# Linear attention: layer norm of the next half earlier, a landing buffer, and the state product in column tiles

## The chip, the cores and the metric

The kernel is one program on one core of a Trainium2 chip. The metric is the device time of one execution in microseconds (us). A run of the kernel is compared by the median of its executions.

## What is computed

The input `x` has 8 sequences of 1024 tokens of 256 numbers. Four residual steps follow each other, each on the layer norm of what the one before left: softmax attention, a gated feed-forward layer, a decaying linear attention, and the same feed-forward layer again. The change lies in the third:

```python
q = _phi((x @ W_Q.T).reshape(b, t, H, DK))        # H = 8 heads, DK = 64
k = _phi((x @ W_K.T).reshape(b, t, H, DK))        # _phi(u) = elu(u) + 1
v = (x @ W_V.T).reshape(b, t, H, DK)
gamma = jax.nn.sigmoid(decay_log)
def step(carry, inp):
    S, z = carry
    qt, kt, vt = inp
    S = g4 * S + jnp.einsum('bhi,bhj->bhij', kt, vt)
    z = g3 * z + kt
    num = jnp.einsum('bhij,bhi->bhj', S, qt)
    den = jnp.sum(z * qt, axis=-1, keepdims=True) + EPS
    return ((S, z), num / den)
gate = jax.nn.sigmoid(x @ W_g_w.T + W_g_b).reshape(b, t, H, DK)
y = (outputs * gate).reshape(b, t, H * DK)
return y @ W_O.T
```

## The kernel before, in words

`linear_attention_phase` goes through the 8 sequences (`b`), each in two halves of 512 tokens, each half in four chunks of 128 tokens; `ch` is the chunk in the sequence (0 to 7), `c` the chunk in the half (0 to 3). The first and the last sequence are written out, and the six between are one hardware loop on every engine (`run_batches`, L1339). Each engine runs its own list in the order of the code; semaphores (`Signal`) tie the lists together.

**TensorE, one half.** Twelve projections to q, k and gate (L323, 128x512 outputs, six matmuls each), with two output projections of the half before among them. Then the scores and key transposes of chunk c=0, the first projection to v (L332), the denominators (L1686) and three more projections to v. Then the chunks. With short names that the text uses from here on, chunk c is

- **Sc**, the masked scores of chunk c+1 (L1675, `scores`), for c < 3;
- at c=0 only, the spread of the inverse denominators over 64 rows (L1700, `spread`);
- **V**, values of the own chunk (L1716, `outputs`): eight products with a stationary operand of 128x64, a moving one of 128x128, each written to the upper or the lower 64 partitions;
- **E**, values of earlier chunks through the state S (L1721, `outputs`), absent for ch=0; it waits for `s_done`;
- **St**, the chunk's addition to the state (L1731, `state`): four products 128x128 by 128x128, of which only the two diagonal 64x64 blocks are used; absent for ch=7;
- **O**, the output projection of chunk ch-2 (L1742, twelve matmuls of 256 columns), for c >= 2;
- **K**, the key transposes of chunk c+1 (L1663, `keys`), absent at c=3 and at ch=6.

**VectorE (DVE).** `phi_item` (L1494) finishes each q and k projection and so frees its PSUM bank: projection 11, the last of the gate, waits for phi item 7. Between the items stand the key sums (L1511), their products with q (L1520) and the statistics of the next half's layer norm (L132). After item 7 and the remaining sums come the aggregation of the statistics (L140), the masks on the scores of the first chunk (**AD**, L1504, two per chunk), the scaled keys (**ks**, L1499), the inverse (L1525, L1527), the normalisation (L156) and a transpose in 32x32 squares (L256, `dve_blocks`). In a chunk: AD of chunk c+1, at c=0 the four `gate_scale` (L1533), `gated` of chunk ch-1 (L1557), **upd**, the update of S (L1546, L1548), the residual (L1563), and ks of chunk c+1. `update_state` is two instructions of 64 rows.

**GpSimd (POOL).** `decayed_state` (L1425) multiplies S by its decay once E has read it; `gated_low` (L1431) makes the low part of the gated values, which O needs; `pool_low` (L281) makes the low part of the next half's transposed input.

**ScalarE (ACT)** makes the high parts (L1449 of the gated values, L276 of the input). **SyncE (SP)** moves the 32x32 squares with 16 DMAs (`sp_move`, L271), which start when the half's projections are all done, because they land in the buffer of the low part (`ln_xl`), which the projections read.

Of the kernel before, what the change touches and what calls it, by code (L numbers as in the profile page):

```python
# [21 lines left out]
P = 128  # L22
# [200 lines left out]
class Turned:  # L223
# [54 lines left out]
    def pool_low(self, pool, unit, par, raw=None):  # L278
        hi, lo = self.parts[par]
        pool.wait_ge(self.hi_done.sem, self.hi_done.at(unit, 1))  # L280
        self.nc.gpsimd.tensor_tensor(lo[:], self.landing(par, raw), hi[:].bitcast(F32),  # L281
                                     ALU.subtract).then_inc(self.lo_done.sem, 1)

    def pe_wait(self, pe, unit):

# [983 lines left out]
def linear_attention_phase(nc, block, env, io, front, following, signals, ff2_signals):  # L1269
# [6 lines left out]
    with ExitStack() as ctx:  # L1276
# [19 lines left out]

        yg = stage[:, STAGE - NP * P:STAGE].rearrange("p (j t) -> p j t", j=NP)
        yg_hi, yg_lo = sb("yg_hi", [P, NP, P], F32R), sb("yg_lo", [P, NP, P], F32R)
        head_sum, z_last = sb("head_sum", [P, SUM + 3 * DUP]), sb("z_last", [P, NP])

        NC = TB
# [27 lines left out]
        def next_of(b, half, last):  # L1329
# [2 lines left out]
                return front, b * NHALF + half + 1  # L1332
            return following, 0

        w_o_raw = stage[:, KT * LB_COLS:KT * LB_COLS + NP * M].rearrange("p (k m) -> p k m", k=NP)

        def run_batches(eng, turn):
# [5 lines left out]
        @block.sync  # L1343
        def _(sp):
            sp.wait_ge(*env["ff1_down_end"])
            sp.dma_start(dist, io["dist"]).then_inc(const_loaded, 16)
            sp.wait_ge(env["lin_lo"], LIN_PIECES)
            sp.wait_ge(prep_wo, 2)
            load_ff_weights(sp, env, io)

            def turn(b, first, last):
                for half in range(NHALF):
                    nfront, n = next_of(b, half, last)
                    wait_alone(sp, proj_ready.sem, proj_ready.at(b, NITEM * (half + 1)), front.sp_passed)
                    nfront.sp_move(sp, n, 0)

            run_batches(sp, turn)

        @block.gpsimd
        def _(pool):  # L1360
            def turn(b, first, last):
                for half in range(NHALF):
                    if half > 0 or not first:
                        gated_low(b, UT * half - 1)
                    if first and half == 0:
                        pool.wait_ge(decays, 1)
                    for j in range(NP):
                        pool.wait_ge(phi_done.sem, phi_done.at(b, 2 * NP * half + 2 * j + 1))
                        nc.gpsimd.tensor_tensor(qsT[:, j, :].rearrange("p (c t) -> p c t", t=P),  # L1369
                                                qT[:, j, :].rearrange("p (c t) -> p c t", t=P),  # L1370
                                                Gq[:, j, :].unsqueeze(1).to_broadcast([P, UT, P]),
                                                ALU.mult).then_inc(qs_done.sem, 1)
                    nfront, n = next_of(b, half, last)
                    nfront.ln.pool_rstd(pool, n)
                    for c in range(UT):
                        decayed_state(b, UT * half + c)
                        if last and half == NHALF - 1 and c == 0:
                            following.ln.pool_rstd(pool, 1)
                        if c > 0:
                            gated_low(b, UT * half + c - 1)  # L1380
                        if c == 2:
                            nfront.pool_low(pool, n, 0)
                        if last and half == NHALF - 1 and c < 2:
                            ff2_high(c)
                        if last and half == NHALF - 1 and c == 3:
                            ff2_high(2)
                    if first and half == NHALF - 1:
                        ff_float()
                if last:
                    following.ln.pool_rstd(pool, 2)  # L1390
                    gated_low(b, TB - 1)
# [44 lines left out]
        def _(act):  # L1436
# [14 lines left out]
            def turn(b, first, last):  # L1451
                for half in range(NHALF):
# [23 lines left out]
                    for c in range(UT - 1):  # L1476
                        gated_high(b, UT * half + c)
                        if c == 0:
                            nfront, n = next_of(b, half, last)
                            nfront.act_high(act, n, 0)  # L1480
                if last:
                    gated_high(b, TB - 1)

# [3 lines left out]
        def _(dve):  # L1487
# [77 lines left out]
            def turn(b, first, last):  # L1565
                for half in range(NHALF):
# [5 lines left out]
                    for it in range(2 * NP):  # L1572
# [9 lines left out]
                                sums_by_query(b, half, j)  # L1582
                        if it >= UT - 1 and it < 2 * UT - 1:
                            nln.dve_tile_stats(dve, nturn, [it - (UT - 1)])
                        if rest and it in (2, 5):
                            residual(b, c0 - 2 + it // 5)
                    nln.dve_aggregate(dve, nturn)
                    if first and half == 0:
                        dve.wait_ge(decays, 2)
                        nc.vector.tensor_tensor(D[:], D[:], dist[:, 1, :].unsqueeze(1).to_broadcast([P, HB, P]),  # L1590
# [4 lines left out]
                    decayed_scores(b, c0, 1)  # L1595
                    scaled_keys(b, c0)
                    inverse(b, half)
                    nln.dve_normalise(dve, nturn)
                    nfront.dve_blocks(dve, nturn, (front, b * NHALF + half))
                    for c in range(UT):  # L1600
                        ch = c0 + c
                        if c + 1 < UT:
# [3 lines left out]
                            gate_scale(b, half)  # L1606
                        if c >= 1:
                            gated(b, ch - 1)
                        if ch + 1 < NC:
                            update_state(b, ch)  # L1610
                        if c >= 2:
                            residual(b, ch - 2)
                        if c + 1 < UT and ch + 2 < NC:
                            scaled_keys(b, ch + 1)
                        if last and half == NHALF - 1:
                            if c == 0:
                                following.ln.dve_stats(dve, 1)
# [12 lines left out]
        def tensor(pe):  # L1630
# [71 lines left out]
                                                    start=True, stop=True)  # L1702
                last.then_inc(spread_ready.sem, 1)

            def outputs(b, half, c):

                ch = UT * half + c
                bank = PS[:, OUT_BANK[ch % 2], :]
# [5 lines left out]
                for j in range(NP):  # L1714
                    for r in range(2):
                        last = nc.tensor.matmul(bank[r * DK:(r + 1) * DK, j * P:(j + 1) * P], v[:, c, 2 * j + r, :],  # L1716
                                                AD[:, ch % 2, r, j, :], start=j == 0, stop=ch == 0, skip_group_check=True)
                if ch > 0:
                    pe.wait_ge(s_done.sem, s_done.at(b, ch))
                    for j in range(NP):  # L1720
                        last = nc.tensor.matmul(bank[:, j * P:(j + 1) * P], S[:, j, :], qsT[:, j, c * P:(c + 1) * P],  # L1721
                                                start=False, stop=True, skip_group_check=True)
                last.then_inc(o_ready.sem, 1)

            def state(b, half, c):
                ch = UT * half + c
                pe.wait_ge(ks_done.sem, ks_done.at(b, ch + 1))
                if ch == 0:
                    pe.wait_ge(s_done.sem, s_done.at(b, 0))
                for j in range(NP):  # L1730
                    last = nc.tensor.matmul(PS[:, ST_BANK, j * P:(j + 1) * P],  # L1731
                                            ks[:, 2 * j:2 * j + 2, :].rearrange("p h d -> p (h d)"),
                                            v[:, c, 2 * j:2 * j + 2, :].rearrange("p h d -> p (h d)"), start=True, stop=True)
                last.then_inc(st_ready.sem, 1)

            def out_projection(b, ch):
# [8 lines left out]
            def turn(b, first, last):  # L1745
                for half in range(NHALF):
# [21 lines left out]
                    for c in range(UT):  # L1768
# [3 lines left out]
                        if c == 0:  # L1772
                            pe.wait_ge(v_done.sem, v_done.at(b, c0 + UT))
                            pe.wait_ge(qs_done.sem, qs_done.at(b, NP * (half + 1)))
                            spread(b, half)
                        outputs(b, half, c)
                        if ch + 1 < NC:
                            state(b, half, c)
                        if c >= 2:
                            out_projection(b, ch - 2)  # L1780
                        if c + 1 < UT and ch + 2 < NC:
# [103 lines left out]
```

## Time and profile before

| what | value |
|---|---|
| time, median of 3 runs | 1893.97 us (1893.68 to 1898.6) |
| the profiled execution's own time | 1895.06 us |
| its span | 1893.3 us |
| TensorE matmul busy | 1850.9 us, 98% of the span |
| VectorE, ScalarE, GpSimd busy | 71%, 47%, 31% |
| granted TensorE clock, mean over the span | 0.995 |
| chain that ended last, by engine | PE 83%, DVE 5%, POOL 4%, issue 3%, ACT 2% |
| linear attention, sequences 1 to 8 | about 830 to 1610 us from the span's start |
| one pass of the hardware loop | 99.5 us (low parts L281 at 1106.88 and 1206.40) |
| in the half of the rows: scores Sc of chunk 0, spread, start | 1240.47, 1241.56 us |
| in the half before: O of the last chunk, start | 1206.49 us |

[...] "issue" as a releaser means that the profile shows nothing that the engine waited for.

### The profile page before, as it was taken

Reading aid. Unit: us, or ns where it says so; the run is one execution under the profiler, and the core shown is the slowest. Engines: PE = TensorE matmul, PEld = TensorE weight load, DVE = VectorE, ACT = ScalarE, POOL = GpSimd, SP = SyncE. Lnnn points to the kernel's source line nnn. Section 1 sums busy time; section 2 is a strip of 40 time slices with the busy share of each in tenths; the row PEclk is TensorE's granted clock in tenths of the full one; section 3 lists DMA queues with packets and bytes.
Section 4 is the critical chain, followed back from the end, with each engine's and each line's share of the span. In section 5 each row is a group of like instructions: output and inputs, shape, how many; then the busy total and the mean of one; then the engine's idle time right before and its main releaser. Section 6 shows DMA issues by size and latency. Waiting matters only on the chain.

```text
span 1893.3 us, 38759 instructions
## 1 busy us (share of the span) xinstructions
PE 1850.9 (98%) x13633; PEld 1567.4 (83%) x13633; DVE 1350.0 (71%) x2679; ACT 881.4 (47%) x1717; POOL 589.5 (31%) x525
## 2 busy tenths in 40 slices
PE   8999999999999999999999999999999999999998
PEld 7888888888888888878887878888888887888887
DVE  6566566556668888787776767676767777878885
ACT  6656656665654444453333333333333333444443
POOL 5313203321332232233433333333333334522211
PEclk9999999999999999999999999999999999999999
DMA  7100000000022122220000000000000001222322
GB/s 245 42 1 0 0 0 0 0 0 0 12 69 40 29 30 33 30 64 13 10 13 9 12 13 12 13 12 13 12 13 12 12 12 18 39 62 63 65 56 57
DMA packets 230678, 53.98 MB, mean 29 GB/s; under 512 B 209696, under 2 KB 228768, under 8 KB 230176
## 3 DMA queue, kind: packets, MB, share of 16 engines
q1 hardware_dynamic: 229296, 49.53, 12.9%
q10 hardware_dynamic: 1264, 2.76, 0.4%
q8 instruction: 88, 1.44, 0.3%
q14 instruction: 30, 0.25, 0.0%
HBM read 18.69 MB, written 8.39 MB: 14 GB/s over the span
## 4 chain that ended last, share of the span: by engine, by line
PE 83%; DVE 5%; POOL 4%; issue 3%; ACT 2%; SPq 2%; DMA 1%; DVEq 0%; ACTq 0%; POOLq 0%
PE PS L1204 17%; PE PS L323 14%; PE PS L1213 9%; PE PS L332 7%; PE PS L862 7%; PE PS L833 6%; PE PS L1742 3%; PE PS L1675 3%; PE PS L851 3%; PE PS L1716 3%; PE PS L1721 3%; PE PS L1731 2%; PE PS L873 2%; SPq L271 2%; PE PS L1663 1%
## 5 line engine op out<-in xcount | busy, mean ns | idle before, releaser
L323 PE MATMUL PS<-ln_xh,lin_w 128*128 128x512 f32 x768 | 254.5, 401 | 17.9 <-issue 12.1
L1136 ACT ACTIVATE ff_silu<-PS 128x512 f32<-128x512 f32 x192 | 114.4, 597 | 234.6 <-PE PS L1204 206.5
L1171 DVE SCALAR_TENSOR_TENSOR ff_h<-PS,ff_silu 128x512 f32<-128x512 f32 x192 | 131.2, 684 | 110.7 <-PE PS L1204 94.0
L323 PEld LDWEIGHTS PS<-ln_xh,lin_w 128*128 128x128 f32 x768 | 147.2, 192 | 57.1 <-issue 14.0
L569 POOL TENSOR_TENSOR qk<-qk,swapped 64x128 f32<-64x128 f32 (+2 forms) x96 | 96.8, 1008 | 240.6 <-DVE swapped L713 234.8
L1155 DVE TENSOR_TENSOR ff_h_lo<-ff_h,ff_h_hi 128x512 fp32r<-128x512 f32 x192 | 164.9, 859 | 0.4
L862 PE MATMUL PS<-probT,v_a 128*128 128x128 f32 x1152 | 153.3, 278 | 0.0
L323 PE MATMUL PS<-ln_xl,lin_w 128*128 128x512 f32 x384 | 152.5, 397 | 0.0
L862 PEld LDWEIGHTS PS<-probT,v_a 128*128 128x128 f32 x1152 | 139.5, 192 | 14.3 <-ACT probT L633 7.4
L833 PE MATMUL PS<-qk 128*128 128x512 f32 (+3 forms) x384 | 145.2, 489 | 1.2 <-POOL qk L569 1.1
L723 DVE TENSOR_REDUCE neg_max<-PS 128x1 f32<-128x256 f32 (+7 forms) x128 | 95.7, 752 | 62.4 <-PE PS L836 61.0
L167 POOL TENSOR_SCALAR ln_var_eps<-ln_mean_var 128x4 f32<-128x4 f32 x64 | 15.4, 241 | 400.3 <-DVE ln_mean_var L140 400.3
L1449 ACT ACTIVATE lin_yg_hi<-stage 128x512 fp32r<-128x512 f32 x64 | 40.4, 631 | 213.3 <-DVE stage L1557 134.3
L1122 ACT ACTIVATE ff_h_hi<-ff_h 128x512 fp32r<-128x512 f32 x192 | 119.5, 622 | 5.9 <-DVE ff_h L1171 5.9
L1425 POOL TENSOR_TENSOR lin_state<-lin_state,lin_decay_c 128x512 f32<-128x512 f32 x48 | 50.0, 1041 | 229.4 <-PE PS L1721 229.4
L1369 POOL TENSOR_TENSOR lin_qsT<-lin_qT,lin_decay_q 128x512 f32<-128x512 f32 x64 | 99.3, 1567 | 66.1 <-DVE lin_qT L1494 56.1
L1431 POOL TENSOR_TENSOR lin_yg_lo<-stage,lin_yg_hi 128x512 fp32r<-128x512 f32 x64 | 81.9, 1279 | 118.9 <-ACT lin_yg_hi L1449 118.9
L1464 ACT ACTIVATE ln_xn<-PS 128x512 f32<-128x512 f32 x128 | 76.5, 598 | 80.2 <-PE PS L323 71.6
L623 ACT ACTIVATE prob<-PS,neg_max 128x256 f32<-128x256 f32 (+7 forms) x128 | 94.4, 738 | 14.0 <-DVE neg_max L723 10.5
L1213 PE MATMUL PS<-lin_w,ff_h_hi 128*128 128x256 f32 x384 | 97.6, 287 | 2.8 <-issue 2.0
L1213 PE MATMUL PS<-ff_w_hi,ff_h_hi 128*128 128x256 f32 x384 | 97.8, 288 | 1.8 <-issue 1.6
L640 ACT ACTIVATE oT_hi<-PS 128x128 fp32r<-128x128 f32 x128 | 35.5, 277 | 135.1 <-PE PS L862 134.1
(191 smaller groups left out, 5348.8 us busy)
## 6 DMA issues: line engine op xcount, KB each, us to landing
ff_raw<-ln_xn SPq DMA_DIRECT2D x464, 32.0 KB, 2.0
ln_xl<-ln_xn SPq DMA_DIRECT2D x288, 32.0 KB, 2.0
out_x<-X SPq DMA_DIRECT2D x15, 512.0 KB, 2.9
X<-in_x SPq DMA_DIRECT2D x7, 1024.0 KB, 5.3
stage<-in_w_lin SPq DMA_DIRECT2D x1, 2048.0 KB, 8.3
stage<-in_w_gate SPq DMA_DIRECT2D x2, 768.0 KB, 7.3
stage<-in_w_up SPq DMA_DIRECT2D x2, 768.0 KB, 8.8
stage<-in_w_down SPq DMA_DIRECT2D x2, 768.0 KB, 10.2
```

The source lines that it names most:

```text
L323: last = nc.tensor.matmul(out, w, x, start=n == 0, stop=n == len(terms) - 1)
L332: last = nc.tensor.matmul(out, x[:, at], w, start=n == 0, stop=n == len(terms) - 1)
L569: done = nc.gpsimd.tensor_tensor(to, to, swapped[rows, 2 * half + s, some], ALU.add)
L833: last = nc.tensor.matmul(bank[:, 0:w], qk[:, 0, h, i * P:(i + 1) * P], qk[:, 1, h, c:c + w], start=True, stop=not diag)
L862: last = nc.tensor.matmul(O, V[:, j, h * DA:(h + 1) * DA], probT[:, n % 2, j, :], start=j == 0, stop=j == i)
L1122: nc.scalar.activation(h_hi[:, slot(par, f), :], h[:, f % 2, :], ACT.Copy).then_inc(hi_done.sem, 1)
L1136: nc.scalar.activation(silu[:, f % NB_GU, :], PS[:, f % NB_GU, :], ACT.Silu, scale=W_SCALE).then_inc(silu_done.sem, 1)
L1155: nc.vector.tensor_tensor(h_lo[:, slot(par, f), :], h[:, f % 2, :], h_hi[:, slot(par, f), :].bitcast(F32), ALU.subtract).then_inc(lo_done. ...
L1171: nc.vector.scalar_tensor_tensor(h[:, f % 2, :], PS[:, NB_GU + f % NB_GU, :], W_SCALE, silu[:, f % NB_GU, :], ALU.mult, ALU.mult).then_inc ...
L1204: ins = nc.tensor.matmul(PS[:, bank, :], w, x, start=n == 0, stop=n == len(parts) - 1)
L1213: ins = nc.tensor.matmul(Y[:, t // 2, (t % 2) * M:(t % 2 + 1) * M], a[:, slot(par, f), t * P:(t + 1) * P], w[:, f % NF, :], start=f == 0 a ...
L1369: nc.gpsimd.tensor_tensor(qsT[:, j, :].rearrange("p (c t) -> p c t", t=P), qT[:, j, :].rearrange("p (c t) -> p c t", t=P), Gq[:, j, :].uns ...
```

## The change

In the linear attention alone (the last line concerns a scratch area that is made smaller to make room for the new buffer):

```diff
+        landing = sb("landing", [P, KT, UN])
...
+        def landing_of(nfront):
+            return landing[:] if nfront is front else None
...
@@ SyncE @@
                     nfront, n = next_of(b, half, last)
-                    wait_alone(sp, proj_ready.sem, proj_ready.at(b, NITEM * (half + 1)), front.sp_passed)
-                    nfront.sp_move(sp, n, 0)
+                    if nfront is not front:
+                        wait_alone(sp, proj_ready.sem, proj_ready.at(b, NITEM * (half + 1)), front.sp_passed)
+                    nfront.sp_move(sp, n, 0, landing_of(nfront))
@@ GpSimd @@
+                        if c == 2:
+                            nfront.pool_low_part(pool, n, 0, 0, landing_of(nfront))
                         if c > 0:
                             gated_low(b, UT * half + c - 1)
                         if c == 2:
-                            nfront.pool_low(pool, n, 0)
+                            nfront.pool_low_part(pool, n, 0, 1, landing_of(nfront))
@@ ScalarE @@
-                            nfront.act_high(act, n, 0)
+                            nfront.act_high(act, n, 0, landing_of(nfront))
@@ VectorE @@
                         if it >= UT - 1 and it < 2 * UT - 1:
                             nln.dve_tile_stats(dve, nturn, [it - (UT - 1)])
+                        if it == 2 * UT - 2:
+                            nln.dve_aggregate(dve, nturn)
...
-                    nln.dve_aggregate(dve, nturn)
+                    nln.dve_normalise(dve, nturn)
+                    nfront.dve_blocks(dve, nturn, (front, b * NHALF + half))
...
                     inverse(b, half)
-                    nln.dve_normalise(dve, nturn)
-                    nfront.dve_blocks(dve, nturn, (front, b * NHALF + half))
...
                             gated(b, ch - 1)
+                        if c + 1 < UT and ch + 2 < NC:
+                            scaled_keys(b, ch + 1)
                         if ch + 1 < NC:
                             update_state(b, ch)
                         if c >= 2:
                             residual(b, ch - 2)
-                        if c + 1 < UT and ch + 2 < NC:
-                            scaled_keys(b, ch + 1)
@@ TensorE @@
             def state(b, half, c):
                 ch = UT * half + c
                 pe.wait_ge(ks_done.sem, ks_done.at(b, ch + 1))
-                if ch == 0:
-                    pe.wait_ge(s_done.sem, s_done.at(b, 0))
+                pe.wait_ge(s_done.sem, s_done.at(b, ch))
                 for j in range(NP):
-                    last = nc.tensor.matmul(PS[:, ST_BANK, j * P:(j + 1) * P],
-                                            ks[:, 2 * j:2 * j + 2, :].rearrange("p h d -> p (h d)"),
-                                            v[:, c, 2 * j:2 * j + 2, :].rearrange("p h d -> p (h d)"), start=True, stop=True)
+                    for r in range(2):
+                        at = j * P + r * DK
+                        last = nc.tensor.matmul(PS[r * DK:(r + 1) * DK, ST_BANK, at:at + DK], ks[:, 2 * j + r, :],
+                                                v[:, c, 2 * j + r, :], start=True, stop=True)
...
-                        outputs(b, half, c)
+                        chunk_values(b, half, c)
                         if ch + 1 < NC:
                             state(b, half, c)
+                        earlier_values(b, half, c)
...
-    nc = bacc.Bacc("TRN2", target_bir_lowering=False, num_devices=1)
+    nc = bacc.Bacc("TRN2", target_bir_lowering=False, num_devices=1, dynamic_dma_scratch_size=8192)
```

`pool_low_part` is `pool_low` for one of two pieces of 512 columns; the second piece gives the signal.

TensorE's order in chunks c=1 and c=2 of a first half. L1675 is Sc, L1716 is V, L1721 is E, L1731 is St and L1663 is K. Before:

```order
L1675 MATMUL PS<-lin_qT,lin_kT 128x128 x8
L1716 MATMUL PS<-lin_AD,lin_v 64x128 x8
L1721 MATMUL PS<-lin_qsT,lin_state 128x128 x4
L1731 MATMUL PS<-lin_v,lin_ks 128x128 x4
L1663 MATMUL PS<-ident,lin_kT 128x128 x4
```

After, where the same places of the code have the lines L1693, L1734, L1746, L1757 and L1681:

```order
L1693 MATMUL PS<-lin_qT,lin_kT 128x128 x8
L1734 MATMUL PS<-lin_AD,lin_v 64x128 x8
L1757 MATMUL PS<-lin_v,lin_ks 64x64 x8
L1746 MATMUL PS<-lin_qsT,lin_state 128x128 x4
L1681 MATMUL PS<-ident,lin_kT 128x128 x4
```

St stands ahead of E, right behind V, and is eight products of 64x64 in place of four of 128x128.

VectorE's order around phi items 6 and 7 of a first half. Before (L1494 is the phi item, L1511 and L1520 are the key sums and their products with q):

```order
L1494 SCALAR_TENSOR_TENSOR lin_qT<-PS,ln_xn 128x512
L1518 COPY lin_z_last<-lin_zq 128x1
L1520 TENSOR_TENSOR lin_zq<-lin_zq,lin_qT 128x512
L132 BN_STATS ln_stats<-X 128x6
L1494 SCALAR_TENSOR_TENSOR lin_kT<-PS,ln_xn 128x512
L1511 SCALAR_TENSOR_TENSOR lin_AD<-lin_tmp_a,lin_kT 128x512 x2
```

After (the same places have the lines L1511, L1535, L1537 and L1528):

```order
L1511 SCALAR_TENSOR_TENSOR lin_qT<-PS,ln_xn 128x512
L1535 COPY lin_z_last<-lin_zq 128x1
L1537 TENSOR_TENSOR lin_zq<-lin_zq,lin_qT 128x512
L132 BN_STATS ln_stats<-X 128x6
L140 BN_AGGR ln_mean_var<-ln_stats 128x2 x4
L1511 SCALAR_TENSOR_TENSOR lin_kT<-PS,ln_xn 128x512
L1528 SCALAR_TENSOR_TENSOR lin_AD<-lin_tmp_a,lin_kT 128x512 x2
```

The aggregation L140 has moved ahead of phi item 7, for which projection 11 waits.

VectorE's order behind the sums, up to the first updates of S, in the first half of the first sequence (L1590, the causal mask put on the decay table, stands only there). L1504 is AD, L1499 ks, L1546 upd. Before:

```order
L1520 TENSOR_TENSOR lin_AD<-lin_AD,lin_qT 128x512
L140 BN_AGGR ln_mean_var<-ln_stats 128x2 x4
L1590 TENSOR_TENSOR lin_decay<-lin_decay,lin_AD 128x1024
L1504 TENSOR_TENSOR lin_AD<-PS,lin_decay 128x512 x2
L1499 TENSOR_TENSOR lin_ks<-PS,lin_decay_k 128x512
L1525 TENSOR_SCALAR lin_zq<-PS 128x128
L1527 RECIPROCAL lin_zq<-lin_zq 128x128
L156 TENSOR_SCALAR ln_xn<-X,ln_mean_var,ln_rstd 128x8x32 x4
L256 STREAM_TRANSPOSE ln_xn<-ln_xn 128x1024
L1504 TENSOR_TENSOR lin_AD<-PS,lin_decay 128x512 x2
L1533 SCALAR_TENSOR_TENSOR lin_gate<-lin_gate,PS 128x512 x4
L1546 COPY lin_state<-PS 64x4x64 x2
```

After (L1537 for L1520, L1610 for L1590, L1521 is AD, L1516 ks, L1563 upd):

```order
L1537 TENSOR_TENSOR lin_AD<-lin_AD,lin_qT 128x512
L156 TENSOR_SCALAR ln_xn<-X,ln_mean_var,ln_rstd 128x8x32 x4
L256 STREAM_TRANSPOSE ln_xn<-ln_xn 128x1024
L1610 TENSOR_TENSOR lin_decay<-lin_decay,lin_AD 128x1024
L1521 TENSOR_TENSOR lin_AD<-PS,lin_decay 128x512 x2
L1516 TENSOR_TENSOR lin_ks<-PS,lin_decay_k 128x512
L1542 TENSOR_SCALAR lin_zq<-PS 128x128
L1544 RECIPROCAL lin_zq<-lin_zq 128x128
L1521 TENSOR_TENSOR lin_AD<-PS,lin_decay 128x512 x2
L1550 SCALAR_TENSOR_TENSOR lin_gate<-lin_gate,PS 128x512 x4
L1516 TENSOR_TENSOR lin_ks<-PS,lin_decay_k 128x512
L1563 COPY lin_state<-PS 64x4x64 x2
```

The normalisation and the transpose now stand ahead of the first masks (AD), and ks of the next chunk ahead of upd. Later chunks of the half show the same exchange of ks and upd.

## Rows read from the trace of the kernel before

**Rows 1.** Timeline, TensorE, chunks of a first half: start us, us, engine, line, operation

```profile
1242.69 1.09 PE L1716 MATMUL PS<-lin_AD,lin_v 128*64 128x128 f32 x16
1243.72 1.16 PE L1731 MATMUL PS<-lin_v,lin_ks 128*128 128x128 f32 x8
1244.71 0.60 PE L1663 MATMUL PS<-ident,lin_kT 128*128 128x128 f32 x4
1245.24 1.16 PE L1675 MATMUL PS<-lin_qT,lin_kT 64*128 64x128 f32 x16
1246.33 1.09 PE L1716 MATMUL PS<-lin_AD,lin_v 128*64 128x128 f32 x16
1247.36 1.16 PE L1721 MATMUL PS<-lin_qsT,lin_state 128*128 128x128 f32 x8
1248.35 1.06 PE L1731 MATMUL PS<-lin_v,lin_ks 128*128 128x128 f32 x8
1249.25 0.60 PE L1663 MATMUL PS<-ident,lin_kT 128*128 128x128 f32 x4
...
1255.21 0.60 PE L1663 MATMUL PS<-ident,lin_kT 128*128 128x128 f32 x4
1255.74 1.09 PE L1716 MATMUL PS<-lin_AD,lin_v 128*64 128x128 f32 x16
...
1257.76 1.06 PE L1731 MATMUL PS<-lin_v,lin_ks 128*128 128x128 f32 x8
1258.57 0.36 PE L1742 MATMUL PS<-lin_w_o_hi,lin_yg_hi 128*128 128x256 f32 x1
...
1260.08 0.40 PE L323 MATMUL PS<-ln_xh,lin_w 128*128 128x512 f32 x1
```

**Rows 2.** Timeline, VectorE, chunks of the same half

```profile
1242.88 2.48 DVE L1533 SCALAR_TENSOR_TENSOR lin_gate<-lin_gate,PS 128x512 f32<-128x512 f32 x4
1245.28 0.85 DVE L1546 COPY lin_state<-PS 64x256 f32<-64x256 f32 x2
...
1249.67 0.86 DVE L1548 TENSOR_TENSOR lin_state<-PS,lin_state 64x256 f32<-64x256 f32 x2 [1.03 <-POOL lin_state L1425]
...
1255.87 0.68 DVE L1499 TENSOR_TENSOR lin_ks<-PS,lin_decay_k 128x512 f32<-128x512 f32 x1
```

**Rows 3.** Timeline, GpSimd, end of a second half and the same first half

```profile
1205.16 1.27 POOL L1431 TENSOR_TENSOR lin_yg_lo<-stage,lin_yg_hi 128x512 fp32r<-128x512 f32 x1 [2.00 <-ACT lin_yg_hi L1449]
...
1248.60 1.04 POOL L1425 TENSOR_TENSOR lin_state<-lin_state,lin_decay_c 128x512 f32<-128x512 f32 x1 [12.56 <-PE PS L1721]
...
1257.40 2.38 POOL L281 TENSOR_TENSOR ln_xl<-ln_xl,ln_xh 128x1024 fp32r<-128x1024 f32 x1
```

**Rows 4.** Timeline, VectorE, phi item 7 of a second and of a first half, and its followers

```profile
1177.86 0.67 DVE L1494 SCALAR_TENSOR_TENSOR lin_kT<-PS,ln_xn 128x512 f32<-128x512 f32 x1
...
1229.73 0.67 DVE L1494 SCALAR_TENSOR_TENSOR lin_kT<-PS,ln_xn 128x512 f32<-128x512 f32 x1
...
1234.13 0.37 DVE L140 BATCH_NORM_AGGREGATE ln_mean_var<-ln_stats 128x2 f32<-128x6 f32 x4
...
1236.58 0.95 DVE L1527 RECIPROCAL lin_zq<-lin_zq 128x128 f32<-128x128 f32 x1
1237.45 1.28 DVE L156 TENSOR_SCALAR ln_xn<-X,ln_mean_var,ln_rstd 128x256 f32 x4
1238.88 1.25 DVE L256 STREAM_TRANSPOSE ln_xn<-ln_xn 128x1024 f32<-128x1024 f32 x1
```

**Rows 5.** Timeline, TensorE, projection 11 of those two halves, and the loop's jump between

```profile
1178.34 0.74 PE L323 MATMUL PS<-ln_xh,lin_w 128*128 128x512 f32 x2
...
1210.45 0.61 PE L323 MATMUL PS<-ln_xh,lin_w 128*128 128x512 f32 x1 [2.28 <-issue]
...
1230.46 0.50 PE L323 MATMUL PS<-ln_xh,lin_w 128*128 128x512 f32 x1 [0.25 <-DVE lin_kT L1494]
```

**Rows 6.** Windows, behind that jump: stretch, busy us of PE, PEld, DVE, ACT, POOL, granted clock

```profile
1210.50:1214.00 3.50, 3.50 (x9) 2.72 (x10) 0.56 (x1) 0.65 (x2) 0.00 (x0) 0.53 0.02 5
```

More of the change, by code:

```diff
@@ L282, in pool_low, with pool_low_part @@
                                      ALU.subtract).then_inc(self.lo_done.sem, 1)
+    def pool_low_part(self, pool, unit, par, k, raw=None):
+        hi, lo = self.parts[par]
+        if k == 0:
+            pool.wait_ge(self.hi_done.sem, self.hi_done.at(unit, 1))
+        ins = self.nc.gpsimd.tensor_tensor(lo[:, k, :], self.landing(par, raw)[:, k, :], hi[:, k, :].bitcast(F32), ALU.subtract)
+        if k == KT - 1:
+            ins.then_inc(self.lo_done.sem, 1)
     def pe_wait(self, pe, unit):
@@ L1703, in spread, with chunk_values @@
                 last.then_inc(spread_ready.sem, 1)
-            def outputs(b, half, c):
+            def chunk_values(b, half, c):
                 ch = UT * half + c
@@ L1717, in outputs, with earlier_values @@
                                                 AD[:, ch % 2, r, j, :], start=j == 0, stop=ch == 0, skip_group_check=True)
+                if ch == 0:
+                    last.then_inc(o_ready.sem, 1)
+            def earlier_values(b, half, c):
+                ch = UT * half + c
+                bank = PS[:, OUT_BANK[ch % 2], :]
                 if ch > 0:
@@ L1722, in outputs @@
                                                 start=False, stop=True, skip_group_check=True)
-                last.then_inc(o_ready.sem, 1)
+                    last.then_inc(o_ready.sem, 1)
             def state(b, half, c):
```

## The prediction

> **What bounds the kernel now.** The page comes first: TensorE has work in 98% of the span and makes up 83% of the chain that ended last, so the question is always what TensorE waits for, or how long its own stretches take. Next the timeline of TensorE over one half, read by starts [rows 1]: from V of chunk 0 to the first projection of the next half (1242.69 to 1260.08) the stretches follow without a gap, and the engines beside it have pauses. So in the chunks only two things count: the length of TensorE's stretches, and whether a shorter stretch uncovers another engine. Then VectorE and GpSimd in the same half [rows 2, 3], for how near they are to being uncovered; then the one place in the projections where TensorE does wait for VectorE [rows 4, 5]; last the jump of the hardware loop [rows 5, 6].
>
> **State product in column tiles.** Now St is 8 records in 0.90 us (1248.35 to 1249.25), 0.112 us each for a stream of 128 columns and a load of 128 [rows 1]. V is 16 records of the same 128 columns, on two column tiles, in 1.03 us (1246.33 to 1247.36): eight pairs at 0.112 are 0.90, so the two tiles run at the same time, and 0.13 goes to the change of shape before E. The new St has the shape of V with half the columns in the stream and half in each load. Bounds for a pair: 0.056 if load and stream both halve and overlap as in V, 0.112 if they follow each other. I take 0.056, since V is the nearest row: its loads are as small as the new ones, and it shows no time for them. V, St and the change of shape, which now comes once and behind St, are then 0.90 + 8 x 0.056 + 0.13 = 1.48 us, with some start-up 1.5, against 1.03 + 0.90 = 1.93 (at chunk 0 1.03 + 0.99, by the starts of V, St and K). That is 0.42 a chunk, and 0.5 at chunk 0: 6 x 0.42 + 0.5 = **3.0 us a sequence** on TensorE alone.
>
> [...]
>
> **St waits for the state of the chunk before.** E waited for `s_done`, with St behind it; now St waits itself, directly after V. The chain from E's start is 1.24 us to the decay on POOL (1247.36 to 1248.60), 1.04 for it [rows 3], 0.86 for upd, which starts as it ends [rows 2], and some 0.06 to TensorE: 3.2 us. TensorE has E 1.0, K 0.53, Sc 1.09 and V 0.9 ahead of the next St: 3.5 us [rows 1]. It holds, with 0.3 to spare (before, St stood between too and it was 4.5 us).
>
> **ks ahead of upd.** ks(c+1) needs K(c+1), and upd(c) now queues behind it, and behind upd the next AD. At chunk 1 of a first half ks starts when the four `gate_scale` end, where upd started before (1245.28), so upd ends at 1246.1 + 0.7 = 1246.8. TensorE reaches St at 1242.69 + 1.5 (V, St) + 0.53 (K) + 1.09 (Sc) + 0.93 (V) = 1246.7: a wait of about 0.1. In chunks with Sc between, the 1.09 of Sc covers ks. At chunk 3 of a first half nothing does: there is no Sc. From K's start 1255.21, ks started 0.66 later, at 1255.87 [rows 2]; then ks 0.62, upd 0.86 and 0.06 put St at 2.2 behind K's start. TensorE is there at 0.53 + 0.93 = 1.46. **A wait of 0.75 us**, once a sequence. Before, upd(2) was long done there.
>
> **Low part in pieces, landing buffer.** The low part took 2.38 us in one [rows 3]; two pieces are 1.2 each, by the 1.27 of `gated_low` with the same 512 columns. The first stands between the decay and `gated_low` and lies in a pause of 2.00 us on POOL [rows 3] in which it waits for ACT. In the second half TensorE already waits 0.2 us for `gated_low` ahead of its last O (POOL ends at 1206.43); as V and E between two O's don't shrink, this stays, 0.1 us more at most. The second piece ends some 2 us before TensorE turns to the next half; in one piece, 0.3 us ahead of 1260.08 now, it would have become a wait, so the pieces protect the gain and add none. The DMAs may start when the transpose ends, 4 us earlier: nobody waits for them but ACT, whose pause costs nothing.
>
> **Normalisation and transpose ahead of AD.** They take 1.28 and about 1.4 with the gap (1237.45 to 1240.13, 2.7 us) and now delay AD, ks and the inverse by that: the inverse ends at 1237.53 + 2.7 = 1240.2, less the 0.3 of L140, which left [rows 4]. The spread, its user, starts at 1241.56, by the table of the profile before. Hidden by 1.6 us (1241.56 less 1239.9); without that cover it would be up to 2.7 x 16 halves.
>
> **Aggregation ahead of phi item 7.** Projection 11 waits for phi item 7. In the first half TensorE resumes at 1230.46 with 0.25 idle on the page's count, and phi 7 ends at 1230.40: critical. In the second half phi 7 ends at 1178.53, and the records at 1178.34 show a second one at about 1178.58: no wait, and no slack [rows 4, 5]. The aggregation is 0.37 us in its rows and now also waits for statistics just written. Bounds: 0 (if VectorE finds slack) and 0.45 a half; I take 0.4, as both places have none: **0.8 us a sequence lost**.
>
> **The loop's jump.** TensorE stands 2.28 us for no reason that the profile shows [rows 5]; this is the jump itself, which stands behind five of the eight sequences, and no edit touches it. [...]
>
> **Sum.** 3.0 - 0.75 - 0.1 (chunk 1 and the O) - 0.8 = 1.35 us a sequence, times 8 = 10.8 us. The profiled execution, 1895.06 us (1.8 over its span), becomes 1884.3; it stood 1.1 above the median of 1893.97, so the median becomes **1883.2**.
>
> **Rivals.**
> *The aggregation is free.* If phi 7 has slack or VectorE absorbs it, 6.4 us come back: 1877. For it: VectorE has pauses in the projections; against: none at this place.
> *Loads and streams of a pair follow each other* (slower). Then St's pairs take 0.112, V and St together 1.93, and nothing is saved but the 0.1 at chunk 0; the waits at chunk 3 and O (0.8) and the aggregation (0.8) stay: 1.5 us a sequence lost, 12 us: 1906. It decides from a pair of about 0.08 us on, where the 3.0 has shrunk to the 1.65 of the losses. [...] For it: no row has two column tiles with less than 128 columns in the stream; against: V.
> *The state's chain is uncovered in every chunk.* It has 0.3 us to spare at three places a sequence (St of chunks 2, 5 and 6). If it is 0.65 longer than the rows say, because upd stands behind ks and AD, 3 x 0.35 x 8 = 8.4 us go: 1892, no change.
> *The change does nothing it says.* The landing buffer and the pieces are of this kind, and the sum gives them nothing.
>
> **How the numbers follow.** Forecast 0.47, aggregation free 0.18, chain uncovered 0.15, loads in line 0.15, the rest (clock behind the jumps, something unseen) 0.05. The forecast's own range is 1878 to 1889: pair from 0.05 to 0.075 us, and half of the clock's effect. The whole range leaves out the far half of the slow case and the lowest of the fast one: 1874 to 1899. A measurement of this kernel tells 0.3%, 5.7 us, from no change: faster is below 1888.3 (nine tenths of the forecast, all of the first rival) 0.62, within 0.22, slower 0.16.
>
> **What would show it.** St in the timeline at 16 records in about 0.6 us up to E, V 0.9 before it; at 1.0 us the slow case holds. TensorE idle before St of chunk 3 by 0.75 us, released by VectorE's upd, and before St of chunks 2, 5, 6 not at all. Projection 11 resuming 0.4 us later against projection 10 than before, in both halves. The distance of two low parts one loop pass apart 98.2 in place of 99.5 us. The prediction is wrong if the sequence shortens by over 2 us or grows.

## The result, and the profile after

The changed kernel takes 1886.25 us (median of five, 1884.87 to 1887.98), the kernel before, run beside it, 1897.82: ratio 0.9947 (95% interval 0.9931 to 0.9962). The forecast was 0.9943. Six more runs of the same kernel give 1885.75, ratio 0.9941 (0.9929 to 0.9953). The profiled execution took 1887.98 us, its span is 1886.2.

The page of the changed kernel, busy time and the chain that ended last:

```profile
PE 1829.4 (97%) x14081; PEld 1548.4 (82%) x14081; DVE 1355.4 (72%) x2679; ACT 881.6 (47%) x1717; POOL 605.5 (32%) x541
...
PE 80%; DVE 8%; issue 5%; POOL 3%; ACT 2%; SPq 1%; DMA 1%; DVEq 0%; ACTq 0%; POOLq 0%
```

TensorE's busy time is 21.5 us less, although St has twice as many records now, and VectorE's share of the chain grew from 5% to 8%: part of what TensorE saved became waiting for VectorE. The timeline of TensorE in the first half that corresponds to [rows 1] and [rows 5]:

```profile
1227.87 0.50 PE L332 MATMUL PS<-ln_xh,lin_w 128*128 128x512 f32 x1 [0.76 <-DVE lin_kT L1511]
...
1246.44 1.16 PE L1693 MATMUL PS<-lin_qT,lin_kT 64*128 64x128 f32 x16
1247.54 1.09 PE L1734 MATMUL PS<-lin_AD,lin_v 128*64 128x128 f32 x16
1248.46 0.64 PE L1757 MATMUL PS<-lin_v,lin_ks 128*64 128x64 f32 x16
1249.03 1.16 PE L1746 MATMUL PS<-lin_qsT,lin_state 128*128 128x128 f32 x8
1249.94 0.36 PE L1767 MATMUL PS<-lin_w_o_hi,lin_yg_hi 128*128 128x256 f32 x1
...
1251.45 0.60 PE L1681 MATMUL PS<-ident,lin_kT 128*128 128x128 f32 x4
1251.98 1.09 PE L1734 MATMUL PS<-lin_AD,lin_v 128*64 128x128 f32 x16
1253.69 0.69 PE L1757 MATMUL PS<-lin_v,lin_ks 128*64 128x64 f32 x16 [0.61 <-DVE lin_state L1565]
1254.30 1.16 PE L1746 MATMUL PS<-lin_qsT,lin_state 128*128 128x128 f32 x8
1255.21 0.36 PE L1767 MATMUL PS<-lin_w_o_hi,lin_yg_hi 128*128 128x256 f32 x1
```

Read by starts, since the records overlap (V's is 1.09 us long, and St's starts 0.92 behind its start): V 0.92 us (1247.54 to 1248.46) and St 0.57 (to 1249.03), together 1.49 in place of 1.93. At chunk 3, V to St is 1.71, so 0.79 of waiting, released by upd. Projection 11 waits 0.76 in place of 0.25. VectorE at these two places (compare [rows 4] and [rows 2]), ahead of them its aggregation in the second half before:

```profile
1175.35 0.38 DVE L140 BATCH_NORM_AGGREGATE ln_mean_var<-ln_stats 128x2 f32<-128x6 f32 x4 [0.15 <-DVE ln_stats L132]
...
1226.30 0.41 DVE L132 BATCH_NORM_STATS2 ln_stats<-X 128x6 f32 x1
1226.86 0.38 DVE L140 BATCH_NORM_AGGREGATE ln_mean_var<-ln_stats 128x2 f32<-128x6 f32 x4
1227.15 0.66 DVE L1511 SCALAR_TENSOR_TENSOR lin_kT<-PS,ln_xn 128x512 f32<-128x512 f32 x1
...
1252.08 0.69 DVE L1516 TENSOR_TENSOR lin_ks<-PS,lin_decay_k 128x512 f32<-128x512 f32 x1 [2.07 <-PE PS L1681]
1252.69 0.85 DVE L1565 TENSOR_TENSOR lin_state<-PS,lin_state 64x256 f32<-64x256 f32 x2
```

The aggregation starts 0.56 us behind the start of the statistics, whose record is 0.41 long. It waits 0.15 us for what they write, as the first row says, and phi item 7 stands behind both. At chunk 3, upd waits for nothing but ks, and ks for K.

The totals stand in the groups of TensorE (busy us, mean ns, idle us before them and its releasers). Before:

```profile
L323 PE MATMUL PS<-ln_xh,lin_w 128*128 128x512 f32 x768 | 254.5, 401 | 17.9 <-issue 12.1 <-DVE lin_kT L1494 2.6 <-POOL ln_xl L281 2.0
L1742 PE MATMUL PS<-lin_w_o_hi,lin_yg_hi 128*128 128x256 f32 x256 | 75.7, 296 | 2.3 <-POOL lin_yg_lo L1431 2.2
L1721 PE MATMUL PS<-lin_qsT,lin_state 128*128 128x128 f32 x448 | 64.9, 288 | 2.2 <-DVE lin_state L1548 2.2
```

After:

```profile
L332 PE MATMUL PS<-ln_xh,lin_w 128*128 128x512 f32 x768 | 254.2, 399 | 22.6 <-issue 11.8 <-DVE lin_kT L1511 9.7 <-DVE lin_qT L1511 1.1
L1767 PE MATMUL PS<-lin_w_o_hi,lin_yg_hi 128*128 128x256 f32 x256 | 75.1, 294 | 3.8 <-POOL lin_yg_lo L1448 3.1
L1757 PE MATMUL PS<-lin_v,lin_ks 128*64 128x64 f32 x896 | 36.4, 223 | 7.1 <-DVE lin_state L1565 7.1
```

Two waits grew: for phi item 7 (2.6 to 9.7 us) and for the state (2.2 to 7.1). One went: the 2.0 for the low part L281, at the three turns to the next half that have no jump and where GpSimd was late: inside the first sequence, from the first to the second, and from the seventh to the eighth. The turn to the feed-forward part behind the eighth had such a wait too (0.65 us, in another group), and it went as well.

### The profile page after: what moved, and what is told of

Read it like the earlier page. It is cut to its first block, busy times and chain, and to the rows that moved or that the text cites. A ratio compares the mean times of both kernels' runs of the same rounds, so it can differ in the third digit from the quotient of the medians.

```text
span 1886.2 us, 39692 instructions
## 1 busy us (share of the span) xinstructions
PE 1829.4 (97%) x14081; PEld 1548.4 (82%) x14081; DVE 1355.4 (72%) x2679; ACT 881.6 (47%) x1717; POOL 605.5 (32%) x541
## 4 chain that ended last, share of the span: by engine, by line
PE 80%; DVE 8%; issue 5%; POOL 3%; ACT 2%; SPq 1%; DMA 1%; DVEq 0%; ACTq 0%; POOLq 0%
PE PS L1213 17%; PE PS L332 10%; PE PS L1222 9%; PE PS L341 7%; PE PS L871 7%; PE PS L842 6%; PE PS L1693 4%; PE PS L860 3%; PE PS L1767 3%; PE PS L1746 3%; PE PS L1734 2%; PE PS L882 2%; DVE lin_zq L1528 2%; PE PS L1757 1%; SPq L271 1%
## 5 line engine op out<-in xcount | busy, mean ns | idle before, releaser
L1384 POOL TENSOR_TENSOR lin_qsT<-lin_qT,lin_decay_q 128x512 f32<-128x512 f32 x64 | 98.8, 1560 | 66.1 <-DVE lin_qT L1511 56.1
L1521 DVE TENSOR_TENSOR lin_AD<-PS,lin_decay 128x512 f32<-128x512 f32 x128 | 81.8, 680 | 30.5 <-PE PS L1693 29.5
L156 DVE TENSOR_SCALAR ln_xn<-X,ln_mean_var,ln_rstd 128x256 f32 (+1 forms) x256 | 98.8, 449 | 2.2 <-POOL ln_rstd L170 2.2
```

The source lines that it names most:

```text
L156: last = nc.vector.tensor_scalar(out, x, self.mean_var[:, t, 0:1], self.rstd[:, t:t + 1], ALU.subtract, ALU.mult)
```

## The experiments

**The changed kernel again**, without an edit, as the measure for the others.

> The changed kernel again, as the control of this call. Theory (state product cheaper, aggregation dearer): ratio 0.994 to 0.996 to the kernel before; the rival that the gain is drift between chips: nearer to 1.

1885.75 us (1883.7 to 1887.13). The profiled execution took 1883.7 us, the lowest of the six. In its profile the first projections behind the turns from the first to the fifteenth lie 680.1 us apart (864.77 to 1544.87), in the kernel before 691.2 (864.56 to 1555.74): the whole gain lies in the linear attention. In the profiled execution shown above the first of these projections began at 868.39; the 3.6 us lost ahead of it are not seen here, so they are the scatter of single executions.

**Aggregation behind phi item 7.**

```diff
-                        if it == 2 * UT - 2:
-                            nln.dve_aggregate(dve, nturn)
@@ right behind phi_item(b, half, it) @@
+                        if it == 2 * NP - 1:
+                            nln.dve_aggregate(dve, nturn)
```

> The changed kernel with the aggregation directly behind phi item 7 in place of ahead of it. Theory (projection 11 waits for phi 7, so the aggregation ahead of it costs its own length on TensorE): the stretch of projections 6 to 11 falls back from 9.0 and 9.3 us to 8.5 and 8.8, 0.5 us a half, 16 halves: 8 us less than the control. Rival (the lost half microsecond comes from GpSimd's or ScalarE's work at that time): the stretch stays, and the time stays with the control.

1874.71 us, ratio 0.9881 (0.9864 to 0.9897), 11 us less than the changed kernel. Its group of TensorE, and VectorE's timeline:

```profile
L332 PE MATMUL PS<-ln_xh,lin_w 128*128 128x512 f32 x768 | 251.6, 397 | 14.9 <-issue 11.0 <-DVE lin_kT L1511 2.7 <-DVE lin_qT L1511 1.1
```

```profile
1220.98 0.67 DVE L1511 SCALAR_TENSOR_TENSOR lin_kT<-PS,ln_xn 128x512 f32<-128x512 f32 x1
1221.57 0.36 DVE L140 BATCH_NORM_AGGREGATE ln_mean_var<-ln_stats 128x2 f32<-128x6 f32 x4
```

The wait is back at 2.7: one place in the order costs 7.0 us of waiting, 0.44 a half, and by the starts from projection 6 on 0.51 a half, 8.2 us in all. The two profiled executions, 1875.66 and 1883.7 us, lie 8.0 apart, so the place explains that difference; the medians lie 3 us further apart, and no run tells what these are. Phi 7 starts at 1220.98, as the record of the statistics before it ends (1220.64 + 0.41 = 1221.05), and the aggregation, 0.93 us behind their start, shows no wait for them.

**Scaled keys of the last chunk behind upd.**

```diff
-                        if c + 1 < UT and ch + 2 < NC:
+                        if c + 1 < UT - 1 and ch + 2 < NC:
                             scaled_keys(b, ch + 1)
                         if ch + 1 < NC:
                             update_state(b, ch)
+                        if c + 1 == UT - 1 and ch + 2 < NC:
+                            scaled_keys(b, ch + 1)
```

> The changed kernel with the scaled keys of chunk 3 and 7 behind the state's update again, those of the other chunks ahead of it. Theory (the wait of 0.8 us ahead of the state product of chunk 3 comes from ks, then upd, behind K): V of chunk 3 goes from 1.7 us back to about 0.95, 0.75 us a sequence, 6 us less than the control. Rival (the wait is for S itself, by E, POOL's decay and upd): the wait stays at 0.7 us or more.

1876.34 us, ratio 0.9889 (0.9874 to 0.9904), 9.4 less than the changed kernel. The group of TensorE shows 4.9 as waiting that went (7.1 to 2.2), the starts 0.72 a sequence, 5.8 in all (at chunk 3 V 0.99 in place of 1.71):

```profile
1246.25 1.09 PE L1736 MATMUL PS<-lin_AD,lin_v 128*64 128x128 f32 x16
1247.24 0.69 PE L1759 MATMUL PS<-lin_v,lin_ks 128*64 128x64 f32 x16
```

```profile
L1759 PE MATMUL PS<-lin_v,lin_ks 128*64 128x64 f32 x896 | 36.8, 225 | 2.2 <-DVE lin_state L1565 2.2
```

The mechanism holds: the two profiled executions, 1877.82 and 1883.7 us, lie 5.9 apart, and it explains 5.8. The 3.6 us by which the medians lie further apart are not seen in these profiles, and their cause stays open.

**State product on the full array**, in the new place.

```diff
-                    for r in range(2):
-                        at = j * P + r * DK
-                        last = nc.tensor.matmul(PS[r * DK:(r + 1) * DK, ST_BANK, at:at + DK], ks[:, 2 * j + r, :],
-                                                v[:, c, 2 * j + r, :], start=True, stop=True)
+                    last = nc.tensor.matmul(PS[:, ST_BANK, j * P:(j + 1) * P],
+                                            ks[:, 2 * j:2 * j + 2, :].rearrange("p h d -> p (h d)"),
+                                            v[:, c, 2 * j:2 * j + 2, :].rearrange("p h d -> p (h d)"), start=True, stop=True)
```

> The changed kernel with the state product as four products of 128x128 again, its place and all else as changed. Theory (the column tiles are the gain): V and St together take 1.9 us in place of 1.5, 2.5 to 3.0 us more a sequence, 20 to 24 us over the control, and so about 12 us slower than the kernel before. Rival (the gain is the earlier layer norm and the landing buffer): within 3 us of the control.

1906.92 us, ratio 1.0053 (1.004 to 1.0065): slower than before, 21.2 over the changed kernel. Timeline, TensorE, chunk 2 of the same half:

```profile
1254.70 1.09 PE L1734 MATMUL PS<-lin_AD,lin_v 128*64 128x128 f32 x16
1255.72 1.16 PE L1755 MATMUL PS<-lin_v,lin_ks 128*128 128x128 f32 x8
1256.72 1.06 PE L1746 MATMUL PS<-lin_qsT,lin_state 128*128 128x128 f32 x8
```

V 1.02 and St 1.00 again. Without the tiles, the rest of the change costs more than it gives, 9.7 us against the kernel before.

**The tiles alone**, in the kernel before: the same edit the other way round, at L1731, behind E.

> The kernel before with the state product as eight products of 64x64 in two column tiles, in its old place behind E, and nothing else. Theory: a pair takes 0.056 us, so St falls from 0.90 to about 0.6, less a second change of shape (E to St and St to what follows) of 0.1 each; about 0.2 us a chunk, 1.4 a sequence on TensorE; but the low part, which ended 0.3 us ahead of TensorE's turn to the second half, now ends behind it and takes back 0.5 a sequence: 5 to 8 us faster than before, ratio 0.996 to 0.997. Rival (a state product in the old place costs no second change of shape): 2.1 a sequence or more, 12 us. Rival (nothing from tiles alone, only from the place behind V): same as before.

1888.87 us, ratio 0.9961 (0.9948 to 0.9974). Timeline, TensorE:

```profile
1246.49 1.16 PE L1721 MATMUL PS<-lin_qsT,lin_state 128*128 128x128 f32 x8
1247.58 0.69 PE L1733 MATMUL PS<-lin_v,lin_ks 128*64 128x64 f32 x16
```

St takes 0.6 here too, but E takes 1.09 in place of 1.00 [rows 1] and K 0.59 in place of 0.53: the shape changes twice more, about 0.1 each time. The place behind V is what saves this. The wait for the low part that I expected in every sequence, 0.5 us, shows in two of the eight first halves, 0.4 and 0.7 us.

**No landing buffer.** SyncE waits for the half's projections again.

```diff
-            return landing[:] if nfront is front else None
+            return None
...
-                    if nfront is not front:
-                        wait_alone(sp, proj_ready.sem, proj_ready.at(b, NITEM * (half + 1)), front.sp_passed)
+                    wait_alone(sp, proj_ready.sem, proj_ready.at(b, NITEM * (half + 1)), front.sp_passed)
```

> The changed kernel without the landing buffer: the squares land in the buffer of the low part again and the DMAs wait for the end of the projections, all else as changed. Theory (the landing buffer buys nothing by itself as long as the high part is made before GpSimd's first piece in chunk 2): ACT makes the high part at about 14 to 15 us behind the first Sc and GpSimd's first piece waits for it by 1 to 2 us, behind it the low part of the gated values and the O that needs it: 0 to 1 us a sequence, so 0 to 8 us slower than the control. Rival (the early DMAs are worth much): over 8 us slower. Rival (they disturb the weight and stream reads of TensorE): faster than the control.

1891.3 us, ratio 0.9972 (0.996 to 0.9983): some 5.5 us over the changed kernel. Its waits of TensorE from 820 to 1560 us (total, times, longest), then ScalarE and GpSimd at the end of a second half:

```profile
PE PS L1766 <- POOL lin_yg_lo L1447: 5.8, 8, 1.6
```

```profile
1001.02 1.06 ACT L276 ACTIVATE ln_xh<-ln_xl 128x1024 fp32r<-128x1024 f32 x1 [4.57 <-DMA ln_xl<-ln_xn]
```

```profile
1002.16 1.27 POOL L289 TENSOR_TENSOR ln_xl<-ln_xl,ln_xh 128x512 fp32r<-128x512 f32 x1 [0.97 <-ACT ln_xh L276]
1003.39 1.26 POOL L1447 TENSOR_TENSOR lin_yg_lo<-stage,lin_yg_hi 128x512 fp32r<-128x512 f32 x1
```

Here the high part starts 5.2 us behind ScalarE's instruction before it (995.82); in the changed kernel, run again, it is 1.25 (996.48 to 997.73), some 4 us sooner. Without the buffer the transfer lands so late that the first piece, which stands ahead of `gated_low`, waits for it and holds `gated_low` back, and the last O with it. In the group of all O's, the idle time is 9.0 us against 3.8. So the buffer protects against a wait that the pieces bring. No run takes both out of the changed kernel.

**Low part in one**, behind `gated_low`, with the buffer.

```diff
-                        if c == 2:
-                            nfront.pool_low_part(pool, n, 0, 0, landing_of(nfront))
...
-                            nfront.pool_low_part(pool, n, 0, 1, landing_of(nfront))
+                            nfront.pool_low(pool, n, 0, landing_of(nfront))
```

> The changed kernel with the low part in one piece of 1024 columns behind the low part of the gated values in chunk 2, as before, the landing buffer kept. Theory: the one piece ends at about the time of the second of two, ahead of TensorE's turn by 1 us or more, since with the landing buffer its inputs are early: within 2 us of the control. Rival (the pieces protect the gain, as the prediction said): TensorE waits for the low part at the turns, 0.5 us or more a sequence, 4 us or more.

1894.72 us, ratio 0.9989 (0.998 to 0.9998): 9 us over the changed kernel, and my expectation fell. The wait for the low part accounts for little: 1.4 us at two turns, and 0.8 at the turn to the feed-forward part. Most of the rest lies at four of the five jumps. Its waits of TensorE from 820 to 1560 us:

```profile
PE PS L332 <- DVE stage L1572: 14.6, 4, 3.9
...
PE PS L332 <- issue: 2.4, 1, 2.4
PE PS L332 <- POOL ln_xl L281: 1.4, 2, 0.7
```

Those of the changed kernel, run again:

```profile
PE PS L332 <- issue: 11.1, 5, 2.4
```

The four long ones carry the name of a VectorE instruction that ended 0.6 to 1.0 us before the projection started (1206.31 against 1207.28 at the jump shown in the last section), while the branch record ran until 1207.01: the engine stands in the jump. 14.6 + 2.4 against 11.1 is 5.9 us. The last four runs have two jumps in place of five, and the last section looks into the jump itself.

**Both repairs**: the aggregation behind phi item 7 and the scaled keys of the last chunk behind upd, together.

> The changed kernel with both edits of the runs before: aggregation behind phi item 7, and the scaled keys of chunk 3 behind the state's update. Theory (the two waits stand one behind the other on TensorE, each with its own price): both gains add, 0.5 us a half and 0.75 a sequence, 14 to 20 us less than the control, ratio to before about 0.984. Rival (what one gives back the other wait takes): no better than the better of the two, 0.988.

1868.73 us, ratio 0.9846 (0.9834 to 0.9859). 17.0 less than the changed kernel, against 20.4 for the two apart.

**Two sequences per pass of the loop**: two of the five jumps are left, with and without the change.

```diff
-            with eng.Fori(0, NB - 2) as p:
-                turn(p + 1, False, False)
+            with eng.Fori(0, (NB - 2) // 2) as p:
+                turn(p * 2 + 1, False, False)
+                turn(p * 2 + 2, False, False)
```

With both repairs:

> Both repairs, and the hardware loop of the linear attention as three passes of two sequences, so that three of five backward jumps are gone. Theory (TensorE's pause at the turn is the jump with its fetch of instructions, and the low clock behind it follows from the pause): at each of the three turns the pause of 2.2 to 2.7 us and mostly 1.6 us of low clock go, 8 to 12 us less than with the repairs alone, 1857 to 1861 us, ratio to before about 0.979. Rival (the pause at the turn is a wait for another engine that the profile does not name): the turns keep it, within 2 us of the repairs alone.

1861.09 us, ratio 0.9812 (0.9798 to 0.9825): the fastest, 25 us below the change and 37 below the kernel before. Against the repairs alone it is 7.6 us, where 8 to 12 were expected. The waits for the low part and for the moved aggregation are gone from its group:

```profile
L332 PE MATMUL PS<-ln_xh,lin_w 128*128 128x512 f32 x768 | 250.3, 395 | 8.9 <-issue 5.2 <-DVE lin_kT L1512 2.7 <-DVE lin_qT L1512 1.0
```

The kernel before, with this loop:

> The kernel before with two sequences in a pass. Theory (jump theory, and in the kernel before a second wait lies hidden behind the jump: the low part, seen at the two turns without a jump, where the last O takes 2.3 us in place of 1.5): at three turns the pause shrinks from 2.5 to 0.8 us and the low clock mostly goes: 5 to 9 us faster than before, and the straight turns take 2.3 to 2.4 us. Rival (nothing lies behind the jump): 11 us and more, turns of 1.5 us.

1890.61 us, ratio 0.9954 (0.9941 to 0.9968). Its waits of TensorE, 820 to 1500 us:

```profile
PE PS L323 <- issue: 5.0, 2, 2.5
PE PS L323 <- POOL ln_xl L281: 4.1, 6, 0.7
```

In the same window of the kernel before, TensorE stood 12.1 us at jumps and 1.4 for L281. Of the 7.1 us that three jumps less save (12.1 to 5.0), 2.7 come back (1.4 to 4.1) as a wait for the low part, which the jump had hidden. The changed kernel with this loop:

> The changed kernel with two sequences in a pass. Theory: as with the repairs, 8 to 12 us less than the changed kernel, 1874 to 1878 us; straight turns take 1.54 us, since the pieces end the low part in time. It is also the base for the run beside it.

1874.95 us, ratio 0.9877 (0.9862 to 0.9892). It has no wait for a low part, so here the change is worth 15.7 us, and 11.6 with five jumps. And with the low part in one:

> The low part in one piece and two sequences in a pass. With one sequence in a pass the one piece cost 9 us. Theory (5 to 7 of these came from four jumps of 4.7 to 5.0 us in place of 3.5, at each of which two fetches of instructions overlap, and from longer low clock behind them; the rest is a wait of 0.8 us at turns without a jump): against the changed kernel with two in a pass the jumps are two, the straight turns five at 2.3 us in place of 1.54, so 4 to 7 us over it. Rival (GpSimd's one piece slows TensorE by itself, at every turn): 9 us over it again.

1878.76 us, ratio 0.9895 (0.988 to 0.991): 3.8 more. Its group of TensorE:

```profile
L332 PE MATMUL PS<-ln_xh,lin_w 128*128 128x512 f32 x768 | 251.9, 396 | 19.2 <-DVE lin_kT L1510 9.8 <-issue 4.8 <-POOL ln_xl L281 3.6
```

3.6 us of waiting for the low part are as much as the difference; its two jumps, 3.71 and 3.54 us, are as short as others. One piece costs 9 us with five jumps and 3.8 with two, though its wait then shows at more turns: most of the 9 lay at the jumps.

## Why the prediction was right

The sum was 1.35 us a sequence, 10.8 in all; measured were 11.6 and, in the second set of runs, 11.5. Its steps:

- **State product in column tiles: right.** V and St 1.49 us against 1.5 forecast, a pair 0.058 by the starts of its records, against 0.056. With four full products in the same place, V and St take 2.02 and the kernel loses 0.5%. The rival that loads and streams of a pair follow each other, 0.112 a pair, fell: each load's record is 0.14 us long, and the eight pairs take 0.57 us all the same, so a load runs beside the matmuls of other pairs.
- **St's wait at chunk 3: right**, 0.79 against 0.75, released by upd. The rival of the uncovered chain fell: St of chunk 2 stands directly behind V. Its spare 0.3 us was enough.
- **Chunk 1 and the O: right**, V of chunk 1 1.02 (1243.29 to 1244.31), some 0.1. For `gated_low`, E to the last O of a second half takes 1.26 us in place of 1.18, 0.1 a sequence.
- **Aggregation: right in kind, too small.** The step "the aggregation is 0.37 us ... I take 0.4" measured 0.52 a half by the starts from projection 6 on (8.46 to 8.97 and 8.82 to 9.34), 1.04 a sequence. That it "now also waits for statistics just written" stood in the text, but was priced too low. The rival of a free aggregation fell.
- **Low part in pieces: wrong.** "The pieces protect the gain and add none" missed the three turns without a jump, where the kernel before already waited for L281: start of the last O to next projection 2.3 to 2.4 us there, 1.5 now, 0.8 x 3 = 2.4 us gained. The row [rows 3] was read in a half of the loop alone, whereas the first sequence and the loop's exit have other turns.
- **Landing buffer: wrong.** "Nobody waits for them but ACT": through ACT and the first piece `gated_low` waits, and the buffer is worth 5.5 us once the pieces are there. The sum gave the buffer nothing, and since the change has both, it lost nothing by that.
- **Jump: as said**, 3.3 to 3.8 us in this kernel (3.5 to 4.1 before); that an edit of GpSimd's list can lengthen it (4.7 to 5.0 us at four of five jumps in place of 3.3 to 3.7) was not foreseen. The "half of the clock's effect" in the range was my estimate, and no run changes the clock alone; the granted clock behind the jump was 0.53 in 3.5 us [rows 6], and 18 matmuls there take 1.6 us more than behind a jump without such a drop (5.8 us and not 4.2).

The parts together: chunks shorter by 0.78 in a first half and 1.20 in a second, less 1.04, is 0.94 a sequence, 7.5 in all, plus the 2.4 of the turns, 9.9. At the end of the stage the wait of 0.8 at the turn to the feed-forward part went, and one of 0.9 for VectorE's AD, ahead of Sc in the same half, came. The remaining 1.6 is as much as one drop of the clock behind a jump costs; such drops stand behind four jumps in the profile of before and behind three in that of after. That was seen, not tried. So the closeness of 10.8 to 11.5 is partly luck: the aggregation cost 1.9 us more than forecast and the chunks gave 1.4 less, and the turns (2.4) and the unexplained 1.6 made up for it. One pass became 98.8 us (1108.55 to 1207.35) where 98.2 was forecast: 0.24 is the aggregation, 0.28 a longer jump.

## What to carry to other kernels

Two small products whose full form computes unused blocks are worth trying on two column tiles, beside another product of the same tile shape: here the tiles alone gave 8.0 us in the old place, and in the new one 21.2 against the full form. When a stage is moved to fill a gap, look for what stands in line behind it on its engine at the one place where the other engine already waits: two such places, a few lines of code, held 17.0 us, more than the 11.5 that the change itself had won. A wait that a jump hides can come back when the jump goes, as 2.7 us did here (1.4 to 4.1), so read the turns that have none of it as well.

## What the runs showed of the hardware

**The loop's jump was longer where a second fetch of instructions started inside it.** TensorE's backward jump lasts 3.3 to 3.9 us by the branch records of the traces here, but for seven cases. Inside it, 0.9 to 1.2 us behind its start (1.4 and 1.5 at two of the seven), one 16 KB instruction fetch starts. Where a second 16 KB fetch starts inside the jump, the jump takes 4.1 to 5.0 us: once in the kernel before (4.08), twice without the landing buffer (4.75, 5.00), four times with the low part in one (4.66 to 4.99). These are all seven. At the other four jumps of the kernel before, another fetch started 0.6 us ahead of the jump and ended inside it, and they took 3.5 to 3.6. The DMA queues in one jump with the low part in one, 1202 to 1207.2 us (packets, MB, share of 16 engines):

```profile
q8 instruction: 2, 0.03, 4.5%
```

And of the changed kernel, run again, 1200 to 1203.8 us:

```profile
q8 instruction: 1, 0.02, 1.8%
```

Two fetches took 0.045 x 16 x 5.2 = 3.7 us, 1.9 each; the one alone 0.018 x 16 x 3.8 = 1.1. From the last record of O to the next projection it is 4.14 us (1203.14 to 1207.28) against 2.41 (1201.35 to 1203.76). The low part in one changes nothing on TensorE, so an edit of GpSimd's list made TensorE's jump longer. Which engine's list the other fetch serves stays open, and so does the reason why it falls together with the jump.

**A change of tile shape cost about 0.1 us on TensorE here.** V takes 0.92 us before a St of its own shape and 1.02 to 1.03 before E; E 1.00 and, before the tiled St, 1.09. The weight loads of the same traces show where it goes. In the kernel before, St has E's shape, and its first load starts at 1248.24, one matmul ahead of its own first at 1248.35; in the changed kernel St's behind V starts at 1248.35, one pair ahead of 1248.46. Where the shape changes, the first load starts with its own matmul: E's behind V, both at 1247.36, and in the changed kernel E's behind St, 1249.02 and 1249.03.
